# Normed rows through PSUM in a graph-layer kernel: who adds the constant row and x

**Profile.** The page is one execution under the profiler, slowest core; times in us unless marked ns, Lnnn a source line. Parts: engine busy times, 40 slices in busy tenths (PEclk is TensorE's granted clock), DMA queues, the critical chain, the costliest instruction groups (busy, mean ns, idle before and its releaser), DMA issues.

```text
span 1521.9 us, 20192 instructions
## 1 busy us (share of the span) xinstructions
PE 1423.4 (94%) x6107; PEld 914.1 (60%) x6107; DVE 1188.3 (78%) x3281; ACT 950.3 (62%) x1865; POOL 1050.9 (69%) x804
## 2 busy tenths in 40 slices
PE   7788999999999999999999999999679999999994
PEld 2225666666666666666666666666447766666663
DVE  8998999999999999999999999998325554454452
ACT  0005888888888878888888888888424444443331
POOL 5002677777777777777777777776528878888886
PEclk9989999999999999999999999999879999999997
DMA  9994899989998989899899998997547877777775
GB/s 312 341 308 148 267 272 278 281 275 276 270 277 271 271 276 277 271 276 278 271 275 278 281 276 269 279 272 227 108 117 137 137 131 140 140 139 139 140 110 58
DMA packets 143788, 348.09 MB, mean 229 GB/s; under 512 B 20960, under 2 KB 105920, under 8 KB 118592
## 3 DMA queue, kind: packets, MB, share of 16 engines
q1 hardware_dynamic: 71552, 268.78, 52.8%
q0 software_dynamic: 72128, 78.02, 30.7%
HBM read 163.21 MB, written 183.53 MB: 228 GB/s over the span
## 4 chain that ended last, share of the span: by engine, by line
PE 41%; POOL 18%; DVE 15%; issue 11%; ACT 9%; DMA 5%; SPq 0%; DVEq 0%; POOLq 0%; ACTq 0%
POOL out_rows L404 17%; PE ps_u L590 11%; PE ps_h L602 11%; PE ps_f L622 10%; ACT hs L441 6%; DVE hs L920 4%; DMA xs<-in_x 4%; PE ps_a L634 3%; DVE high_hot L799 3%; ACT h_t L490 3%; DVE low_hot L798 2%; PE ps_u L593 2%; DVE soft L944 2%; PE ps_a L610 2%; DVE stats L745 1%
## 5 line engine op out<-in xcount | busy, mean ns | idle before, releaser
L377 POOL DMA_INDIRECT segment_sums<-row_now,add_idx x196 | 318.7, 1626 | 154.8 <-DMA segment_sums<-row_now,add_idx 75.5
L441 ACT ACTIVATE hs<-xs,shift,rstd 128x256 f32<-128x256 f32 x784 | 404.5, 590 | 0.0
L404 POOL DMA_INDIRECT out_rows<-xg,out_idx x196 | 315.6, 1610 | 92.1 <-issue 64.2
L367 POOL DMA_INDIRECT look_now<-slot_table,look_idx x196 | 216.1, 1102 | 155.4 <-DMA slot_table<-slots_i 96.0
L590 PE MATMUL ps_u<-xs,ident 128*128 128x512 f32 x588 | 281.5, 601 | 2.2 <-DVE hs L920 2.2
L745 DVE BATCH_NORM_STATS2 stats<-xs 128x6 f32<-128x256 f32 x784 | 265.0, 411 | 7.2 <-DMA xs<-in_x 7.1
L359 POOL DMA_INDIRECT xg<-in_x,dst_i x196 | 194.6, 993 | 59.6 <-issue 56.2
L920 DVE TENSOR_TENSOR hs<-hs,ps_u 128x1024 f32<-128x1024 f32 x147 | 179.0, 1218 | 56.7 <-PE ps_u L593 42.5
L602 PE MATMUL ps_h<-w_in_s,h_t 128*128 128x256 f32 x784 | 183.9, 388 | 19.9 <-ACT h_t L490 19.9
L991 DVE TENSOR_SCALAR xs<-xs 128x1024 f32<-128x1024 f32 x49 | 36.2, 739 | 189.8 <-ACT xs L512 189.8
L622 PE MATMUL ps_f<-wf_s,soft 128*128 128x256 f32 x784 | 182.3, 386 | 0.0
(11 more groups left out here) (131 smaller groups left out, 2137.6 us busy)
## 6 DMA issues: line engine op xcount, KB each, us to landing
xs<-in_x SPq DMA_DIRECT2D x98, 1024.0 KB, 7.8
out_rows<-hs SPq DMA_DIRECT2D x98, 1024.0 KB, 5.1
segment_sums<-zeros SPq DMA_DIRECT2D x5, 5280.0 KB, 38.7
row_now<-segment_sums SPq DMA_DIRECT2D x49, 528.0 KB, 3.9
attr<-in_attr_t SPq DMA_DIRECT2D x49, 128.0 KB, 8.8
xg<-in_x,dst_i POOLq DMA_INDIRECT x196, 3.3
look_now<-slot_table,look_idx POOLq DMA_INDIRECT x196
segment_sums<-row_now,add_idx POOLq DMA_INDIRECT x196
```

The costliest lines, as they stand in the source:

```text
L367: pool.indirect_dma_start(look_now[:, q % 4, j:j + 1], None, table[:, :], at(look_idx[:, c:c + 1])).then_inc(looked[q % 4], 16)
L377: pool.indirect_dma_start(sums[:, :], at(add_idx[:, q % RN, j:j + 1]), row_now[:, q % RN, j], None, compute_op=ALU.add).then_inc(added, 16)
L404: pool.indirect_dma_start(out[:, :], at(out_idx[:, q % 4, j:j + 1]), f_out_rows[:, q % 4, j], None, compute_op=ALU.add).then_inc(out_added ...
L441: ins = act.activation(hs[:, g % HS, a], xs[:, g % XS, a], ACT.Relu, bias=shift[:, q % 2, c:c + 1], scale=rstd[:, q % 2, c:c + 1])
```

**Starting point.**

| what | before |
|---|---|
| median of 3 runs | 1524.78 us (1524.62 to 1526.06) |
| profiled execution, time / span | 1523.66 us / 1521.9 us |
| TensorE matmul busy | 1423.4 us (94%) |
| VectorE busy | 1188.3 us (78%) |
| GpSimd busy | 1050.9 us (69%) |
| ScalarE busy | 950.3 us (62%) |
| DMA share in 400 to 600 us | 0.91, 274 GB/s |

**Task.**

```python
h = jnp.maximum(_layernorm(x, axis=-1), 0.0)
p = h @ W_in2f
Wij = (ssp(edge_attr @ Wf1 + bf1) @ Wf2 + bf2) * edge_weight      # ssp(v) = softplus(v) - log(2)
m = segment_sum(p[dst] * Wij, src, num_segments=100000)
out = x + h + ssp(m @ Wo1 + bo1) @ Wo2 + bo2
```

**Modification.** ScalarE writes the normed stream rows to PSUM, TensorE adds the constant row there for all four halves, and VectorE adds x and writes `hs`, in eight parts of two rows per partition and quad. The projection copy on ScalarE no longer multiplies by the edge weight; the message product on VectorE does, in four instructions in place of one. The order of the work within a quad is changed on ScalarE, TensorE and VectorE.

```diff
             def norm_stream(q, b):          # ScalarE
-                    ins = act.activation(hs[:, g % HS, a], xs[:, g % XS, a], ACT.Relu, bias=..., scale=...)
-                ins.then_inc(stream_normed, 1)
+                for k in range(KC):
+                    part = 8 * q + 2 * b + k
+                    if part < KC:
+                        act.wait_ge(lone_opened, 1)
+                    else:
+                        act.wait_ge(part_summed, part - KC + 1)
+                    for i in range(2):
+                        ins = act.activation(ps_u[:, k, bass.ts(i, F)], xs[:, g % XS, a], ACT.Relu, bias=..., scale=...)
+                    ins.then_inc(stream_normed, 1)
             def copy_proj(q):
-                for j in range(JT):
-                    ins = act.activation(proj[:, j], rows[:, j], ACT.Identity, scale=weight[:, c:c + 1])
+                for k in range(KC):
+                    ins = act.activation(proj[:, 2 * k:2 * k + 2].rearrange("p j f -> p (j f)"), ps_h[:, k], ACT.Copy)
             for q in range(QUADS):
+                norm_edges(q)
+                norm_stream(q, 0)
+                if q:
+                    copy_proj(q - 1)
                 if q >= 2:
                     keep_rows(q - 2)
-                norm_edges(q)
-                norm_stream(q, 0)
-                if q:
-                    copy_proj(q - 1)
                 norm_stream(q, 1)
...
                 act.activation(flat(soft[:, :, :]), flat(soft[:, :, :]), ACT.Ln, bias=1.0).then_inc(log_done, 1)
-                norm_stream(q, 3)
...
                     seed(q + 1)
+                norm_stream(q, 3)

-            def copy_x(q, b):               # TensorE
-                for k in range(2):
-                    pe.matmul(ps_u[:, k], ident[:, :], xs[...], start=True, stop=False)
-                for k in range(2):
-                    ins = pe.matmul(ps_u[:, k], all_ones[bass.ts(k, BAND), :], lone_parts[...], start=False, stop=True)
-                ins.then_inc(x_copied, 1)
+            def add_lone(q, b):
+                for k in range(KC):
+                    pe.wait_ge(stream_normed, 8 * q + 2 * b + k + 1)
+                    pe.matmul(ps_u[:, k], all_ones[:, :], flat(lone_parts[:, :, :]), start=False, stop=True,
+                              skip_group_check=True).then_inc(lone_added, 1)
             for q in range(QUADS):
                 if q:
                     project(q - 1)
-                copy_x(q, 0)
-                if q:
+                    add_lone(q - 1, 3)
                     turn_row(q - 1)
                     filter_2(q - 1)
+                add_lone(q, 0)
                 filter_1(q)
-                copy_x(q, 1)
                 turn_edges(q)
+                add_lone(q, 1)
                 if q:
                     merge(q - 1)
-                copy_x(q, 2)
+                add_lone(q, 2)

             def message(q):                 # VectorE
-                dve.tensor_tensor(msg[:, q % 2].rearrange("p j f -> p (j f)"), flat(ps_f[:, :, :]), flat(proj[:, :, :]),
-                                  ALU.mult).then_inc(msg_ready, 1)
+                for j in range(JT):
+                    ins = dve.scalar_tensor_tensor(out=msg[:, q % 2, j], in0=rows[:, j], scalar=weight[:, c:c + 1],
+                                                   in1=proj[:, j], op0=ALU.mult, op1=ALU.mult)
+            def combine(q, b):
+                g = 2 * q + b // 2
+                if b % 2 == 0 and g >= HS:
+                    dve.wait_ge(out_stored[g % HS], 16 * (g // HS))
+                for k in range(KC):
+                    a = (b % 2) * 4 + 2 * k
+                    dve.wait_ge(lone_added, 8 * q + 2 * b + k + 1)
+                    dve.tensor_tensor(flat(hs[:, g % HS, a:a + 2]), ps_u[:, k], flat(xs[:, g % XS, a:a + 2]), ALU.add
+                                      ).then_inc(part_summed, 1)
             for q in range(QUADS):
+                if q:
+                    combine(q - 1, 3)
                 if more:
-                    stream_stats(q + 1, 0)
+                    stream_stats(q + 1, 0, 0)
+                if q:
+                    find_equal(q - 1)
+                if more:
+                    stream_stats(q + 1, 0, 1)
                 combine(q, 0)
-                if q:
-                    find_equal(q - 1)
...
                 combine(q, 1)
+                if more:
+                    stream_stats(q + 1, 1, 0)
                 dve.wait_ge(exp_done, q + 1)
                 dve.tensor_scalar(flat(soft[:, :, :]), flat(soft[:, :, :]), EXP_CAP, None, ALU.min).then_inc(capped, 1)
                 if more:
-                    stream_stats(q + 1, 1)
+                    stream_stats(q + 1, 1, 1)
                     variance_terms(q + 1)
+                    variance_square(q + 1)
+                    variance(q + 1)
+                combine(q, 2)
                 dve.wait_ge(log_done, q + 1)
...
-                combine(q, 2)
                 if more:
                     norm_1(q + 1)
                     norm_2(q + 1)
                     norm_3(q + 1)
-                    combine(q, 3, lambda: norm_4(q + 1))
+                    norm_4(q + 1)
```

More of the change, by code:

```diff
@@ L36 @@
 EXP_CAP = 2.0 ** 60
-TENSOR_HALVES = (0, 1, 2)
 BAND = 32
@@ L205, in build @@
         stream_normed = sem("stream_normed")
-        x_copied = sem("x_copied")
-        x_added = sem("x_added")
-        half_summed = sem("half_summed")
+        lone_opened = sem("lone_opened")
+        lone_added = sem("lone_added")
+        part_summed = sem("part_summed")
         filt1_done = sem("filt1_done")
@@ L247, in group_rows @@
             return dram[base:base + GR, :].rearrange("(p a) f -> p a f", a=GA)
[L249 to L256, removed]
         @block.sync
@@ L305, in _ @@
                     g = 2 * q + h
-                    sp.wait_ge(half_summed, 4 * q + 2 * h + 2)
+                    sp.wait_ge(part_summed, 4 * (g + 1))
                     if g == 1:
@@ L432, in norm_edges, with norm_stream @@
                 ins.then_inc(edges_normed, 1)
[L434 to L442, removed]
-                ins.then_inc(stream_normed, 1)
+            def norm_stream(q, b):
+                g = 2 * q + b // 2
[6 more added lines that the diff above has]
+                    for i in range(2):
+                        a = (b % 2) * 4 + 2 * k + i
+                        c = (b // 2) * GA + a
+                        ins = act.activation(ps_u[:, k, bass.ts(i, F)], xs[:, g % XS, a], ACT.Relu,
+                                             bias=shift[:, q % 2, c:c + 1], scale=rstd[:, q % 2, c:c + 1])
+                    ins.then_inc(stream_normed, 1)
             def copy_proj(q):
@@ L448, in copy_proj @@
                     act.wait_ge(msg_ready, q)
-                rows = ps_h[:, :, :].rearrange("p k (a f) -> p (k a) f", f=F)
-                for j in range(JT):
-                    c = q * JT + j
-                    ins = act.activation(proj[:, j], rows[:, j], ACT.Identity, scale=weight[:, c:c + 1])
+                for k in range(KC):
+                    ins = act.activation(proj[:, 2 * k:2 * k + 2].rearrange("p j f -> p (j f)"), ps_h[:, k], ACT.Copy)
                 ins.then_inc(proj_ready, 1)
@@ L461, in keep_rows @@
                                    ps_f[:, w].rearrange("p (a f) -> p a f", f=F), ACT.Copy).then_inc(rows_ready, 1)
-            act.wait_ge(weights_in[2], 16)
             seed(0)
             for q in range(QUADS):
-                if q >= 2:
-                    keep_rows(q - 2)
                 norm_edges(q)
@@ L471, in _ @@
                     copy_proj(q - 1)
+                if q >= 2:
+                    keep_rows(q - 2)
                 norm_stream(q, 1)
@@ L580, in _ @@
                 pe.wait_ge(weights_in[n], 16)
-            def copy_x(q, b):
[L583 to L588, removed]
-                for k in range(2):
-                    pe.matmul(ps_u[:, k], ident[:, :], xs[:, g % XS, a0 + 2 * k:a0 + 2 * k + 2]
-                              .rearrange("p a f -> p (a f)"), start=True, stop=False)
-                for k in range(2):
-                    ins = pe.matmul(ps_u[:, k], all_ones[bass.ts(k, BAND), :], flat(lone_parts[bass.ts(k, BAND), :, :]),
-                                    start=False, stop=True)
-                ins.then_inc(x_copied, 1)
+            for k in range(KC):
+                ins = pe.matmul(ps_u[:, k], all_ones[:, :], flat(lone_parts[:, :, :]), start=True, stop=True)
+            ins.then_inc(lone_opened, 1)
+            def add_lone(q, b):
[3 more added lines that the diff above has]
+                              skip_group_check=True).then_inc(lone_added, 1)
             def project(q):
@@ L661, in _ @@
                     project(q - 1)
-                copy_x(q, 0)
-                if q:
+                    add_lone(q - 1, 3)
                     turn_row(q - 1)
                     filter_2(q - 1)
+                add_lone(q, 0)
                 filter_1(q)
```

(58 more changed lines are left out.)

**Estimate beforehand.** The prediction took a serial loop over VectorE, ScalarE and TensorE to bound the main loop: terms given as 23.7 us per quad, 4.2 more than now, 200 us over 48 quads, so 1730 us, range 1660 to 1785.

**After the run.** Run time went up by 18.7%.

The changed kernel takes 1810.72 us (1810.28 to 1811.06, 4 runs) against 1525.42 us (4 runs) for the kernel before: ratio 1.1869, 95% interval 1.1849 to 1.1890. It is slower by 285 us.

The account below looks back on a forecast made before the run.

Parts of the forecast that it names:

- Main cause: ScalarE, main loop: the row copy, moved behind edge norm, stream norm and projection copy, makes TensorE's filter product wait; chance slower 0.88.
- The serial loop: Main loop, VectorE's cap over ScalarE and TensorE to the next cap: 23.7 us per quad, 4.2 more than now.
- forecast 5.1: VectorE, from the end of the cap: statistics, variance, add, maximum and norm terms, 5.1 us.
- forecast 6.4 in four jobs: ScalarE: edge norm 2.1, stream norm 2.1, projection copy 1.1, row copy 1.1 us.
- forecast 1.5 + 1.35 + 5.45 = 8.3: After the filter product: constant product and add 1.5, edge statistics 1.35, message to cap end 5.45 us.
- the filter product with its constant: TensorE, in the serial loop behind the row copy: filter product and its constant product take 4.1 us.
- The step on what TensorE's saving is worth: Main loop: TensorE loses 5.6 us per quad; if only VectorE's 18.5 us binds, near 1478 us; chance faster 0.09.

**Why the prediction failed in its size.**

The changed kernel is slower because ScalarE's copy of the merged rows, which empties a PSUM tile, now runs three jobs later, and TensorE's filter product, which writes that tile next, waits for it and then runs at a lower clock: with this copy alone put back to its old place the kernel took 1560.6 us in place of 1810.7.

The direction and the main cause held; the time, 1730 us with a range to 1785, was 81 us too low, since one term of the sum was priced at the wrong speed. (A quad is one pass of the main loop; the cap is VectorE's `min`, once per quad; edge norm and stream norm are `norm_edges` and `norm_stream`, the projection copy and the row copy `copy_proj` and `keep_rows`, all four on ScalarE; the filter product is `filter_2` and the projection `project`, both on TensorE.)

**Main cause, as predicted.** The row copy on ScalarE frees the PSUM tile that TensorE's filter product writes next. The change puts it behind edge norm, stream norm and projection copy, and TensorE, never idle there before, waits 4.2 to 5.0 us, 4.64 in most quads. Moving this copy alone back to the front of the quad took the changed kernel from 1810.7 to 1560.6 us. Moving it alone to the back took the kernel before from 1524.6 to 1803.1 us. It is the order of this copy, and not the new way through PSUM, that makes most of the loss; the 250 and 278 us hold the wait and the lower clock behind it.

**The serial loop, as predicted.** The forecast closed a loop from the end of VectorE's cap over ScalarE and TensorE back to the next cap and put it at 23.7 us per quad, 4.2 more than before. Its terms add up to 23.9, and the quad before took 19.71 us in the mean, not the 19.5 of the one that it read; the rise of 4.2 us stands because the two slips cancel, which is luck. The chain of waits of the changed kernel goes through the steps of the loop. Two of its stretches (start, duration, engine, what it writes):

```profile
704.67 0.39 PE ps_f L603 x2
705.06 5.34 PE ps_f L608 x16
710.40 0.23 PE ps_u L580
...
717.80 0.59 DVE soft L937
718.39 1.32 DVE stats L732 x4
...
723.72 2.08 ACT h_rows L420 x4
...
726.19 1.53 ACT ps_u L435 x3
727.72 0.99 ACT proj L444 x2
728.72 0.97 ACT row_now L452 x2
...
729.73 0.60 PE ps_f L603
```

From the end of the cap (718.39) to the edge norm (723.72) 5.33 us, forecast 5.1. From the edge norm to the start of the filter's constant product, which the row copy releases (729.73), 6.01 us, forecast 6.4 in four jobs. From the end of the filter product (710.40) to the end of the cap 7.99 us, forecast 1.5 + 1.35 + 5.45 = 8.3. All of these are within 0.4 us.

**The step that failed: the filter product with its constant, put at 4.1 us.** That was its duration in a loop whose granted clock was 1.00 throughout. It measured 5.7 us (704.67 to 710.40), and up to 7.1 in other quads. Behind the wait that the forecast itself named, the granted clock went from 1.00 to 0.50. The profile before held the warning: between the main loop and the final stage, where TensorE sits idle from 1100 to 1110 us, its granted clock is 0.50, and still 0.56 in the next 10 us, in which the matmuls start again (the column ahead of the last two):

```profile
1100.00:1110.00 10.00, 0.00 (x0) 0.00 (x0) 0.00 (x0) 0.00 (x0) 3.10 (x2) 0.50 0.45 63
1110.00:1120.00 10.00, 7.03 (x16) 3.88 (x17) 0.00 (x0) 1.08 (x2) 0.00 (x0) 0.56 0.49 193
```

When the wait was filled with eight products that nothing reads, the clock stayed at 1.00, the product took 3.72 us again, and the kernel took 1721.6 us. The missing term is 1810.7 - 1721.6 = 89 us, 1.9 us per quad. That the filled kernel ends 8 us from the 1730 that was forecast, with 23.76 us per quad against terms of 23.9, is in part luck: 23.76 is a mean of quads of 23.4 us and of quads of 24.5 to 24.9 us, in which the projection, and no longer the filter product, runs slowly (5.3 to 5.4 us in place of 3.72). "TensorE: Matmul & The Clock Gate" of the Trainium skill, in its section "HAM oscillation — how this bites in real kernels", tells of a kernel in which the wait for a transfer between bursts of matmuls throttles the engine, so that the next burst starts cold, each time round the loop; this trace agrees for a wait on ScalarE, with 0.50 behind a 4.64 us wait.

**The step on what TensorE's saving is worth.** The forecast took the identity copies of x, 5.6 us per quad, for a gain that would show only in part, down to a quad of 18 to 18.5 us set by VectorE, 1478 us in all, if the row copy were not late. With the row copy early and the rest of the change in place it took 1560.6 us, 20.41 us per quad. VectorE's busy time there is 174.8 us in 600 to 800 us, which is 17.8 us per quad, so its busy time was estimated about rightly; but it does not bind alone. The chain of waits of that kernel still leaves VectorE for ScalarE and TensorE in the middle of a quad:

```profile
720.93 0.92 DVE soft L937
...
721.87 0.02 ACT soft L474
...
722.83 1.07 ACT h_t L480 x2
...
723.95 5.41 PE ps_h L588 x16
729.36 0.23 PE ps_u L580
...
729.61 0.29 DVE hs L913
```

The last stream add of a quad stands behind the projection on TensorE, and the projection behind ScalarE's logarithm and transposed copy. And TensorE, relieved of the copies, now idles 2.1 to 2.4 us ahead of the projection and runs it in 5.1 to 5.4 us in 42 of the 49 quads, in 3.72 us in the other 7. Two quads of that kernel, one of each kind, by their caps and projections, and the granted clock in the middle of each projection:

```profile
701.87 0.73 DVE L937 TENSOR_SCALAR soft<-soft 128x1024 f32<-128x1024 f32 x1
704.72 3.72 PE L588 MATMUL ps_h<-w_in_s,h_t 128*128 128x256 f32 x16 [2.15 <-ACT h_t L480]
720.85 0.99 DVE L937 TENSOR_SCALAR soft<-soft 128x1024 f32<-128x1024 f32 x1
723.95 5.41 PE L588 MATMUL ps_h<-w_in_s,h_t 128*128 128x256 f32 x16 [2.41 <-ACT h_t L480]
741.80 0.68 DVE L937 TENSOR_SCALAR soft<-soft 128x1024 f32<-128x1024 f32 x1
...
706.00:707.00 1.00, 1.00 (x7) 0.87 (x6) 1.00 (x2) 1.00 (x3) 0.77 (x1) 1.00 1.01 377
726.00:727.00 1.00, 1.00 (x4) 0.82 (x3) 0.90 (x4) 1.00 (x4) 0.70 (x2) 0.50 0.88 337
```

From cap to cap the first quad takes 18.98 us and the second 20.95. Without the first and the last quad of the loop, six quads with the projection at 3.72 us take 19.0 us in the mean, and forty with the slow one 20.7; the 1.7 us between them is the difference of the two projections (5.41 - 3.72). By an estimate from these rows, 42 x 1.7 = 71 us of this kernel go with the low clock in the projection; with 3.72 us in every quad it would take some 1490 us, 35 us less than the kernel before. So by this estimate the saving on TensorE is there, and the low clock behind the new idle time takes it away and 36 us more; no loss is left over for the hand-over through PSUM. This compares quads of one trace; no run kept the clock up in the projection, so it is not shown by an experiment.

**What to carry to other kernels.**

When an order on one engine changes, look for the instruction that frees a buffer another engine is about to write, and add up what now stands ahead of it: here a copy of about 1 us, put behind three more jobs, cost 250 us, the lower clock behind the wait included. When a wait opens on TensorE, give the matmuls behind it a second price at the lower clock, beside the one from a trace in which TensorE never waited: here the filter product took 5.57 us in the mean behind waits of 4.2 to 5.0 us, and 3.72 us where it had not waited. And work taken off a full engine is worth only what the next loop over the engines leaves of it; TensorE with gaps was slower per matmul here than when it was full, 492 ns per record of the projection against 386.

**What was not expected of the hardware.**

Adding work made the kernel faster: eight unread products per quad, 3.62 us of TensorE's time together, took 89 us off. In that kernel an idle time of 1.19 us ahead of the filter product was followed by a clock of 1.00. In the kernel with the row copy early, idle times of 2.1 to 2.4 us ahead of the projection were followed by 5.1 to 5.4 us in most quads and by 3.72 us in a few, with a mean clock of 0.92 in 600 to 800 us; the idle time just ahead does not tell which it will be, as 3.72 us came behind 2.40 us and 5.41 us behind 2.10.
